# Weighted graph layers whose fetched weight slices serve both steps, with the slots laid in attention's score and log memory

**Profile.** How to read it: one execution, slowest core, us unless ns; L and a number is a source line. 1 busy time by engine, 2 the same in 40 slices (tenths; PEclk the granted TensorE clock), 3 DMA queues, 4 the chain that set the end, 5 groups by cost and what they waited for, 6 DMA issues and landing times. The chain is left out here.

```text
span 2663.1 us, 65432 instructions
## 1 busy us (share of the span) xinstructions
PE 2235.3 (84%) x23024; PEld 1632.8 (61%) x23024; DVE 1865.0 (70%) x3237; ACT 1401.3 (53%) x2673; POOL 1893.2 (71%) x1286
## 2 busy tenths in 40 slices
PE   4676777775695699999999997879986999999998
PEld 3466666665342366666666665334545888888887
DVE  8799999997334699999999994111115666666665
ACT  0398899887003789998998982000004332322322
POOL 3387887870521899999999970777774878887884
PEclk7599999998896799999999998999996999999999
DMA  2356776666842222222222226995992222223224
GB/s 50 118 155 197 200 191 194 181 196 189 198 123 59 52 60 61 58 58 60 55 56 58 61 32 143 204 196 108 208 184 54 57 61 56 61 57 61 57 54 60
DMA packets 241965, 285.31 MB, mean 107 GB/s; under 512 B 162714, under 2 KB 180451, under 8 KB 238566
## 3 DMA queue, kind: packets, MB, share of 16 engines
q1 hardware_dynamic: 193035, 248.38, 38.2%
q0 software_dynamic: 48784, 35.00, 6.9%
HBM read 170.23 MB, written 112.10 MB: 106 GB/s over the span
## 5 line engine op out<-in xcount | busy, mean ns | idle before, releaser
L384 POOL DMA_INDIRECT scratch_slots<-sort_pay,sort_slot x440 | 641.6, 1458 | 196.2 <-issue 195.3
L1921 POOL TENSOR_TENSOR score<-score,rise 125x1000 f32<-125x1000 f32 x261 | 559.8, 2164 | 102.1 <-DVE peaks L1864 57.8
L2296 POOL DMA_INDIRECT gathered_rows<-scratch_projected,src_i x385 | 474.2, 1232 | 124.0 <-issue 116.8
L1864 DVE CUSTOM_DVE_ANT_0 score<-raw,log_in 125x1000 f32<-125x1000 f32 (+1 forms) x348 | 330.9, 967 | 72.3 <-PE raw L1712 53.2
L1789 ACT ACTIVATE rise<-raw 125x1000 f32<-125x1000 f32 (+1 forms) x350 | 311.1, 924 | 65.8 <-PE raw L1712 29.1
L1737 PE MATMUL probsT<-ident,score 125*125 125x125 f32 x2175 | 328.9, 281 | 0.8 <-ACT weighed L1813 0.7
L1878 DVE COPY weighed<-probsT 125x500 f32<-125x500 f32 x500 | 317.1, 672 | 9.7 <-PE probsT L1737 7.7
L861 PE MATMUL built<-pair_weight,hot 125*128 125x125 bf16 x3750 | 248.5, 228 | 85.9 <-DVE pair_weight L806 84.8
L1737 PEld LDWEIGHTS probsT<-ident,score 125*125 125x125 f32 x2175 | 277.0, 188 | 69.3 <-DVE weighed L1878 43.5
L861 PEld LDWEIGHTS built<-pair_weight,hot 125*128 125x128 bf16 x3750 | 226.8, 103 | 102.7 <-DVE pair_weight L806 101.5
L806 DVE TENSOR_TENSOR pair_weight<-hot,w_parts 125x3456 bf16<-125x3456 bf16 x125 | 246.3, 1970 | 17.2
(11 more groups left out here) (305 smaller groups left out, 4265.3 us busy)
## 6 DMA issues: line engine op xcount, KB each, us to landing
weights_in<-scratch_weightsT SPq DMA_DIRECT2D x50, 1093.8 KB
scratch_weightsT<-wT SPq DMA_DIRECT2D x25, 1367.2 KB
scratch_logs<-log SPq DMA_DIRECT2D x75, 437.5 KB
log_in<-scratch_logs SPq DMA_DIRECT2D x75, 437.5 KB
counts_in<-scratch_counts SPq DMA_DIRECT2D x25, 683.6 KB
scratch_counts<-cc SPq DMA_DIRECT2D x24, 683.6 KB
scratch_slots<-sort_pay,sort_slot POOLq DMA_INDIRECT x440
weights_in<-scratch_weightsT SPq DMA_DIRECT2D x50, 127.0 KB
```

The source lines that it names most:

```text
L384: nc.gpsimd.indirect_dma_start(rows, bass.IndirectOffsetOnAxis(ap=slot[:, c:c + 1], axis=0), pay[:, c, :], None).then_inc(sort["placed"][u ...
L1864: nc.vector.tensor_tensor_reduce(out=halves(score[u][h]), in0=seen, in1=halves(log_in[:]), scale=1.0, scalar=FLOOR, op0=ALU.add, op1=ALU.m ...
L1921: nc.gpsimd.tensor_tensor(score[u][h][:, here], score[u][h][:, here], rise[:, b, PIECE * (1 - k):PIECE * (2 - k)], ALU.add).then_inc(added, 1)
L2296: nc.gpsimd.indirect_dma_start(gathered[:, g % GATHERS, k, :], None, projected, bass.IndirectOffsetOnAxis(ap=src_i[:, FIRST + g, k:k + 1], ...
```

**Starting point.**

| what | before |
|---|---|
| time, median of three runs | 2658.57 us |
| profiled execution, time and span | 2664.83 us, 2663.1 us |
| last attention row finished (VectorE, X) | 1619.7 us |
| first and last adding product of the layers (TensorE) | 1642.8 and 1997.9 us |
| last result of the layers (VectorE, X) | 2006.6 us |
| last GpSimd placement ends | 1997.2 us |
| DMA rate, 1580 to 1600 and 1600 to 1620 us | 6 and 2 GB/s |
| DMA rate, 1640 to 1800 us | 195 to 208 GB/s |
| granted TensorE clock, 1640 to 1680, 1720 to 1760, 1840 to 2000 us | 0.93, 0.90, 1.00 |

**Reference program.**

```python
def _gcn_layer(x, src, dst, ew, Ws, bs, Wn, bn, bias):
    msg = x[src] * ew[:, None]
    agg = jax.ops.segment_sum(msg, dst, num_segments=n)
    agg = agg + x
    cnt = jax.ops.segment_sum(jnp.ones_like(ew), dst, num_segments=n) + 1.0
    neigh = agg / cnt[:, None]
    out = x @ Ws.T + bs + neigh @ Wn.T + bn + bias
    return jnp.where(out > 0, out, NEG_SLOPE * out)
x = h
for l in range(2):
    x = _gcn_layer(x, src, dst, ew, W_self[l], b_self[l], W_neigh[l], b_neigh[l], layer_bias[l])
x_out = x_in + x @ W_agg.T + b_agg
```

**Modification.**

- A fetched slice of the first step serves both steps. Once rows of the first step's result `Z` are done, a slice for a later group is also multiplied with the known rows of `Z`, into a second PSUM pair (`ahead`). The sum so far is kept in SBUF (`part`), with `HT` added, by one VectorE operation for each group (`keep_part`).
- The second step fetches and sums only the source tiles that were not known then: 25 tiles for groups 0 and 1, 20, 16 and 12 for groups 2, 3 and 4. Groups 5 and 6 lack 8 and 4 tiles, and these are held in slots from the first step. The number of products stays; the blocks fetched go from 1050 to 942 of 62.5 KB.
- The second step's order becomes 1, 4, 2, 6, 5, 3, 0, so that it ends with the group of one tile.
- The ring has nine slots instead of ten. They and `part` lie in one buffer, `shared`, that attention uses for its scores and its log rows; `HT` lives on through attention, which keeps `weighed` in it.
- Six of the nine first fetches are issued in attention's block: the first as soon as all logs were added, five when the last tile but one has been turned. Three are left in the normalization block.
- The output products alternate between two banks, and their additions to `X` come one group later.

```diff
@@ attention, SyncE
             fetch_last_layer(nc, T, sp, last)
+            with nc.allow_non_contiguous_dma(reason="some columns of some tiles"):
+                loads = weight_plan()[0]
+                sp.wait_ge(summed, TILES * SUMS)
+                fetch_weight_slice(sp, weightsT, ring, loaded, loads[0])
+                sp.wait_ge(turned, (TILES - 1) * TILES)
+                for load in loads[1:FETCHED_EARLY]:
+                    fetch_weight_slice(sp, weightsT, ring, loaded, load)
@@ plan
-SLOTS2 = 2 * (TILES // SLICE)
+SLOTS2 = 9
+EXTRA = 2 * HEADS - 1
+SLOT_WORDS = GROUP * SLICE * P
+SLOT_AT = [EXTRA * N] + [(HEADS - 1) * N + k * SLOT_WORDS for k in range(5)] + [k * SLOT_WORDS for k in range(3)]
+FETCHED_EARLY = 6
+DST_GROUPS = [(TILES - 1, 1)] + [(t, GROUP) for t in range(0, TILES - 1, GROUP)]
+SECOND_ORDER = (1, 4, 2, 6, 5, 3, 0)
+
+def rows_known(k):
+    return [] if k < 2 else list(range(GROUP * (k - 1))) + [TILES - 1]
+
+def first_slices(k):
+    if k == 0:
+        return [(0, 4 * SLICE), (4 * SLICE, TILES)]
+    newest = GROUP * (k - 1) // SLICE if k > 1 else 0
+    turn = newest + 1 if GROUP * (k - 1) % SLICE and k > 1 else newest
+    per = TILES // SLICE
+    return [((turn + s) % per * SLICE, ((turn + s) % per + 1) * SLICE) for s in range(per)]
+
+def second_slices(k):
+    if k < 2:
+        return [(a, b, None) for a, b in (first_slices(0) if k == 0 else [(SLICE * s, SLICE * s + SLICE) for s in range(TILES // SLICE)])]
+    first, end = GROUP * (k - 1), TILES - 1
+    if k == 5:
+        return [(first, 20, 15), (20, end, 20)]
+    if k == 6:
+        return [(first, end, 20)]
+    parts = -(-(end - first) // SLICE)
+    marks = [first + (end - first) * x // parts for x in range(parts + 1)]
+    return [(a, b, None) for a, b in zip(marks, marks[1:])]
@@ weighted_layers, SyncE
-                        sp.wait_ge(chunk_used, chunk - SLOTS2 + 1)
-                        fetch_weight_slice(sp, weightsT, ring, loaded, chunk, t0, n)
+                for load in loads[SLOTS2:]:
+                    sp.wait_ge(chunk_used, load[4])
+                    fetch_weight_slice(sp, weightsT, ring, loaded, load)
@@ weighted_layers, VectorE
+            def keep_part(G):
+                _, k = groups[G]
+                t0, n = DST_GROUPS[k]
+                dve.wait_ge(moved, pairs_of[G][-1] + 1)
+                nc.vector.tensor_tensor(part[saved.index(k)][:, 0:n * P], ahead[:, G % 2, 0:n * P], HT[:, t0 * P:(t0 + n) * P],
+                                        ALU.add).then_inc(part_kept, 1)
@@ weighted_layers, TensorE, sum_slice(u)
+                if step and a1 > GROUP * (half - 2) and a0 < TILES - 1:
+                    pe.wait_ge(rows_done, pairs_in_step)
+                for a in range(a0, a1):
+                    ins = add(agg, Z if step else H, a, (G, "agg") not in begun, u == end_of[G] and a == a1 - 1)
+                    begun.add((G, "agg"))
+                known = [a for a in range(a0, a1) if step == 0 and a in rows_known(k)]
+                if known:
...
+                    for a in known:
+                        ins = add(ahead, Z, a, (G, "ahead") not in begun, not last_known and a == known[-1])
+                        begun.add((G, "ahead"))
                 ins.then_inc(chunk_used, 1)
@@ weighted_layers, TensorE, order
-            for G in range(len(groups) + 1):
-                for j in range(per):
-                    if G < len(groups):
-                        sum_slice(G, j)
...
+            APPLY, TURN, MULTIPLY = 1, 3, 4
+            for u in range(len(uses) + MULTIPLY):
+                if u < len(uses):
+                    sum_slice(u)
+                for G, (step, _) in enumerate(groups):
+                    if u == end_of[G] + APPLY:
+                        apply_weights(G)
+                    if u == end_of[G] + TURN:
+                        turn_rows(G)
+                    if step and u == end_of[G] + MULTIPLY:
+                        multiply_output(G)
```

More of the change, by code:

```diff
@@ L1538, with attention @@
 LAST_LOADS = 3 + EG + 4 + 1
-def attention(nc, T, logs, keysT, X, H, QT, V, ident, last):
+def attention(nc, T, logs, keysT, X, H, HT, QT, V, ident, last, shared, weightsT, ring, loaded):
     PW = 4 * P
@@ L1575, in attention @@
         sem = recorded_semaphores(nc, e, used)
-        log_in = e(nc.sbuf_tensor(unique("log_in"), [P, N], F32))
         key = e(nc.sbuf_tensor(unique("key"), [D, 2, 2, P], F32))
-        extra = e(nc.sbuf_tensor(unique("score"), [P, 2 * HEADS - 1, N], F32))
-        rows = [H[:].rearrange("p t d -> p (t d)")[:, 0:N]] + [extra[:, k] for k in range(2 * HEADS - 1)]
+        extra = shared[0:P, 0:EXTRA * N].rearrange("p (k n) -> p k n", n=N)
+        log_in = shared[0:P, EXTRA * N:(EXTRA + 1) * N]
+        rows = [H[:].rearrange("p t d -> p (t d)")[:, 0:N]] + [extra[:, k] for k in range(EXTRA)]
         score = [rows[HEADS * u:HEADS * (u + 1)] for u in range(2)]
@@ L1587, in attention @@
         rise = e(nc.sbuf_tensor(unique("rise"), [P, 2, 2 * PIECE], F32))
-        weighed = e(nc.sbuf_tensor(unique("weighed"), [P, RING, HEADS, P], F32))
+        weighed = HT[0:P, 0:RING * HEADS * P].rearrange("p (r h d) -> p r h d", h=HEADS, d=P)
         peaks = e(nc.sbuf_tensor(unique("peaks"), [P, 2, HEADS, 2, len(PIECES)], F32))
@@ L1863, in add_logs @@
                         seen = raw[:, h, 0:w]
-                    nc.vector.tensor_tensor_reduce(out=halves(score[u][h]), in0=seen, in1=halves(log_in[:]), scale=1.0, scalar=FLOOR,
+                    nc.vector.tensor_tensor_reduce(out=halves(score[u][h]), in0=seen, in1=halves(log_in), scale=1.0, scalar=FLOOR,
                                                    op0=ALU.add, op1=ALU.max, accum_out=peaks[:, u, h, 0, p:p + 1]).then_inc(summed, 1)
@@ L1957 @@
 SLICE = 5
-SLOTS2 = 2 * (TILES // SLICE)
[L1961 to L1968, removed]
-    per = TILES // SLICE
-    slot = chunk % SLOTS2
-    cols = slice((chunk % per) * SLICE * P, (chunk % per + 1) * SLICE * P)
-    start_rows(sp, ring[:, slot, 0:n, :], weightsT[first:first + n, :, cols].rearrange("t p c -> p t c"), loaded[slot])
@@ L1976, in weighted_layers @@
[L1976 to L1982, removed]
+SLOTS2 = 9
[3 more added lines that the diff above has]
+FETCHED_EARLY = 6
+PART_AT = [3 * SLOT_WORDS + k * GROUP * P for k in range(3)] + [EXTRA * N + SLOT_WORDS + k * GROUP * P for k in range(2)]
@@ new lines @@
+SHARED = PART_AT[-1] + GROUP * P
+DST_GROUPS = [(TILES - 1, 1)] + [(t, GROUP) for t in range(0, TILES - 1, GROUP)]
[7 more added lines that the diff above has]
+    turn = newest + 1 if GROUP * (k - 1) % SLICE and k > 1 else newest
+    per = TILES // SLICE
+    return [((turn + s) % per * SLICE, ((turn + s) % per + 1) * SLICE) for s in range(per)]
@@ new lines, in weight_plan @@
+def weight_plan():
+    loads, uses, held = [], [], {}
+    for k in range(len(DST_GROUPS)):
+        for a, b in first_slices(k):
+            held[k, a] = len(loads)
+            uses.append((k, 0, len(loads), a, b))
+            loads.append((k, a, b))
+    for k in SECOND_ORDER:
+        for a, b, keeps in second_slices(k):
+            if keeps is None:
+                uses.append((k, 1, len(loads), a, b))
+                loads.append((k, a, b))
+            else:
+                uses.append((k, 1, held[k, keeps], a, b))
+    last_use = {load: u for u, (_, _, load, _, _) in enumerate(uses)}
+    free, times = [-1] * SLOTS2, [0] * SLOTS2
+    placed = []
+    for load, (k, a, b) in enumerate(loads):
+        slot = min(range(SLOTS2), key=lambda s: free[s])
+        times[slot] += 1
+        placed.append((k, a, b, slot, free[slot] + 1, times[slot]))
+        free[slot] = last_use[load]
+    return placed, uses
@@ new lines, in weights_at, with fetch_weight_slice, weighted_layers @@
+def weights_at(ring, load):
+    k, a, b, slot, _, _ = load
+    n = DST_GROUPS[k][1]
+    return ring[slot][:, 0:n * (b - a) * P].rearrange("p (t c) -> p t c", t=n)
+def fetch_weight_slice(sp, weightsT, ring, loaded, load):
+    k, a, b, slot, _, _ = load
+    first, n = DST_GROUPS[k]
+    start_rows(sp, weights_at(ring, load), weightsT[first:first + n, :, a * P:b * P].rearrange("t p c -> p t c"), loaded[slot])
+def weighted_layers(nc, T, weightsT, ring, part, loaded, X, H, HT, Z, W, ones, per_node, ident, sort, slots):
+    loads, uses = weight_plan()
+    groups = [(0, k) for k in range(len(DST_GROUPS))] + [(1, k) for k in SECOND_ORDER]
+    half = len(DST_GROUPS)
+    end_of = [max(u for u, (k, step, _, _, _) in enumerate(uses) if (step, k) == g) for g in groups]
+    group_of = {g: G for G, g in enumerate(groups)}
+    saved = [k for k in range(half) if rows_known(k)]
@@ L1983, in weighted_layers @@
     pairs = []
     pairs_of = []
-    for G, (step, t0, n) in enumerate(groups):
+    for step, k in groups:
+        t0, n = DST_GROUPS[k]
         mine = [(step, t, min(2, t0 + n - t)) for t in range(t0, t0 + n, 2)]
@@ L1989, in weighted_layers @@
     pairs_in_step = len(pairs) // 2
```

(106 more changed lines are left out.)

**Outcome.** Run time went down by 0.84%.

The changed kernel takes 2636.2 us (median of four, 2634.83 to 2639.74) against 2657.85 us before (median of four, one execution more than in the table of before): a ratio of 0.9916, with a 95% interval of 0.9895 to 0.9938. That is 21.6 us less. The profiled execution spans 2638.0 us (2663.1 before), 25.1 us less; the profiled execution of before took 2664.83 us, 7 us over its median, and the one of after 2639.74, 3.5 us over, so lengths read from the two profiles add up to more than the medians show.

A forecast was written before the change was run, and what follows sets the result against it. TensorE's sums and GpSimd's placing bound the weighted layers; TensorE's chain would end near 1977 us, but GpSimd near 1985, setting the block's end. Layers end about 21 us earlier: 2658.57 - 21 = 2637 us, range 2626 to 2649.

The forecast's parts named there:

- the forecast's way to about 2655 us: Weighted layers: GpSimd's stalls stay, so it ends at 1997, and early fetches delay attention's end by 5 us or more.
- the forecast's 4 us: Normalization block before the weighted layers: it ends with its own work, not SyncE's issue, 4 us earlier.
- 318 us of work: TensorE's sums: 300 wide products some 258 us, 50 narrow ones 20, weights, turns and outputs about 40.
- 15 of waits and slow clock: TensorE's sums: 15 us more for a clock below 1.00 at the start and short groups whose totals come late.
- 5 of tail: End of TensorE's chain: sums end near 1972 us, the tail at 1977.
- The term for the first attributes: GpSimd's placing: 15 us on the first attributes, within 355 us for its five batches.
- not by 8: GpSimd's placing: 30 us of stalls shrink by only some 8 us, as DMA stays full through the first half.

**Why the prediction was right.**

The forecast was that TensorE's chain would end nearly 30 us earlier, that GpSimd's placements would then set the end of the block and let only 21 us through, and that the time would be 2637 us. It came out at 2636.2.

**The main cause.** The weighted layers end when the later of two things does: TensorE's chain of sums, or GpSimd's placing of five batches for the last layer. Before, the chain was the last (2006.6 us against 1997.2). The change moved the chain's end to 1939.2 us, 67.5 us earlier, and GpSimd's only to 1977.5; all other engines then stand idle for 40.28 us. So the kernel gained 21.6 us where its sums gained more than 60. With one of the five batches left out of the changed kernel, GpSimd ended at 1913.3 us, the chain again at 1939.4, and the kernel took 2598.73 us; with the same batch left out of the kernel before it took 2647.46 us. Leaving one batch out thus brings about 37 us after the change (by then the chain is the last again) and about 12 before: GpSimd sets the end of the changed kernel, and did not set it before.

**Where the 27.5 us came from by which the next block starts earlier.** Attention ends 2.0 us earlier in the profile (1617.7 us against 1619.7); no run isolates that, and with the kernel before but one batch fewer it ended at 1618.4, so most of it may be no part of the change. The early fetches didn't delay attention, as the forecast's way to about 2655 us had it. From there to GpSimd's first instruction it is 18.0 us instead of 22.2: the forecast's 4 us, since SyncE no longer holds the barrier with its queue of issues. The first edge attributes arrive after 4.95 us instead of 14.85, because the slots are full and DMA has little to do at that moment (a share of 0.24 against 1.06): 9.9 us. GpSimd's stalls fall from 31.0 to 27.5 us: 3.5. And the block no longer goes on behind GpSimd: from its end to the next block it is 2.0 us instead of 9.7, 7.8 us. In the profile the rest of the kernel then takes 2.4 us more (658.5 us against 656.1), so that 25.1 us are left; over the six profiles of this study that part ranged from 654.4 to 658.5. The 2.4 us have a place: the first 50 instructions of TensorE in the last layer, done in 10.7 us at a granted clock of 0.57, and before in 8.4 us at 0.74.

**The chain was oversized.** Forecast: 318 us of work (258 for the wide products, 60 for the narrow ones, the weights, turns and outputs), 15 of waits and slow clock, 5 of tail, an end at 1977 us. Measured: 302 us from the first product (1636.65) to the end of the chain at 1938.9. Five wide products take 4.2 us when nothing interrupts them, by the starts of one group and the next (1832.11 and 1836.31 us), and not the 4.37 us shown as the length of a group, which overlaps what follows: 300 take 252 us. (From 4.37 us, as the forecast had it, they would be 262; its 258 fits the 8.58 us of groups of twenty instructions.) That leaves 50 us for everything else, tail included, where the forecast allowed 65. And of the 15 us hardly anything came, since TensorE had no wait for slices and a granted clock of 1.00 from 1642 us on; at 0.50 to 0.78 before that, the 50 narrow instructions of the first step took 7.6 us, and those of the second 5.9. None of this touched the time, as the chain was off the path.

**GpSimd was 7.5 us too late in the forecast**, 1985 us. The term for the first attributes was left at 15 us, though the change empties the queues exactly there and it measured 4.95, the start came 6 us earlier and not 4, and against that the stalls shrank by 3.5 us, not by 8: DMA was still full until 1800 us, and three of the five stalls were 7.3 to 7.8 us. The three errors, 10, 2 and 4.5 us the other way, make up the 7.5. So the mechanism was right, with the order of the two engines and the rough size of the gain. That 2637 was met within 1 us is luck: in the profiles the next block began 27.5 us earlier and not 21, the spans differ by 25.1 us, and the medians by only 21.6, as the profiled execution of the kernel before was 7 us over its median and that of the changed kernel 3.5.

**The changed kernel needs both halves.** With the reuse of slices but all first fetches behind attention, the kernel took 2658.88 us (ratio 1.0004): GpSimd still set the end, but started 13.9 us later, since SyncE's issue held the barrier, and waited 13.70 us for its attributes. With the early fetches but no reuse it took 2669.22 us (ratio 1.0046): TensorE waited 51.0 us for slices and its chain ended at 2006.2 us, behind GpSimd. So in the changed kernel the reuse keeps the chain off the path, and the early fetches pull GpSimd's start and first wait forward. That either half brings nothing to the kernel before isn't shown: neither run is that kernel with one half added. The one without early fetches has 10.3 MB of first fetches in the short block where that kernel has 7.8, and the one without reuse fetches 200 blocks more than it.

**What placements cost the slices** was shown only by the runs: with one batch fewer, the block of the kernel before was 11.6 us shorter though GpSimd didn't end it, and TensorE's waits for slices fell from 40.0 to 32.3 us, 6.1 of these 7.7 us in the stretch of the batch left out. The Trainium skill, page DMA: Bandwidth & Descriptors, section Queues, rings and completion order, says that each DMA engine serves the queues that have work for it in turn, packet by packet. No trace here shows the turns themselves. What they show agrees with it, that the two queues slow each other: GpSimd's five stalls are 7.5 to 8.1 us each in the run without reuse, whose DMA was full throughout, while in the changed kernel, once its last slices have landed, the last two are 2.43 and 2.27 us.

**What to carry to other kernels.**

When a change speeds up the engine that ends a block, look for the engine that was done just ahead of it: here GpSimd had 9.4 us of slack, and a chain made 67.5 us faster gave 21.6. Price the follower with its own new start and first wait, because these can move more than its work does. And fetches issued in a short block ahead of a barrier cost twice: their issue can hold the barrier (13.9 us here), and their bytes delay the first load of the block behind it (8.75 us).

**What the runs showed of the hardware.**

- A long queue of SyncE issues blocks its issuer. Each slice is fetched by two issues. In the changed kernel without early fetches those of the first four slices took 0.3 to 0.5 us each, but for one of 1.3, and from the sixth slice on the second issue of each took about 5 us, so that a slice of 1.25 MB goes out every 5.5 us or so. Its nine slices, issued from 1617.5 us on, held the engine until 1648.4.
- GpSimd's indirect stores, one each 1.49 us, ran at that pace beside full DMA for most of a batch and lost 6.7 to 9.0 us ahead of its last store; with DMA idle for most of the time (a share of 0.05 to 0.40) the loss was 2.3 to 2.5 us. The share at that moment doesn't settle it alone: the third batch lost 3.63 us in the kernel before at a share of 0.30 to 0.43, and 3.90 us in the run without early fetches at 0.75 to 1.01.
- TensorE's granted clock fell to 0.52 and then 0.50 of full speed in the windows in which it did nothing (1940 to 1980 us), the lower of its two levels, 1.2 GHz; it had been at 1.00 in continuous work from 1642 us on. The Trainium skill, page TensorE: Matmul & The Clock Gate, section What's actually happening, gives half rate as the idle state, and the trace agrees. What follows doesn't show that the 40 idle us cost anything. TensorE's first 50 instructions in the last layer (tile `lin`) took 10.7 us at a clock of 0.57 here, but also 10.3 us at 0.59 in the changed kernel with one batch fewer, where TensorE had no such idle time, and 7.8 us at 0.81 in the run without early fetches, whose TensorE had idled for 46 us. Each time TensorE had just done the 25 short turns of a normalization, all or nearly all of them at 0.50. Why the clock rose sooner in one run than in another stays open.
